# A decoder layer on eight cores: the order of the first norms, the strip, the masks and tile A's tail

**Trace summary.** One profiled execution on the slowest core, in us unless ns is written; L12 is line 12 of the kernel. 1 busy time (PEld: TensorE's weight loads), 2 busy tenths in 40 slices (PEclk: granted clock), 3 DMA queues, 4 the chain that ended last, 5 costly groups with the idle time before them and its releaser, 6 DMA issues.

```text
span 59.9 us, 1503 instructions; the slowest of 8 cores (57.9 to 59.9 us)
## 1 busy us (share of the span) xinstructions
PE 51.0 (85%) x514; PEld 40.0 (67%) x514; DVE 42.7 (71%) x183; ACT 36.5 (61%) x97; POOL 22.6 (38%) x51
## 2 busy tenths in 40 slices
PE   0899799959859999899799699999999499999920
PEld 0897576849629594757456456967888189978910
DVE  0058824899999799999999999995578765412120
ACT  0815998999968286483915807769535694530810
POOL 5808440699095708530065340147005503300000
PEclk9999999999999999999999999999999995589999
DMA  0696511788990899778975300000000000000011
GB/s 0 173 220 169 226 38 5 129 111 113 161 92 0 139 320 227 94 113 141 224 261 226 131 3 11 0 0 0 0 0 0 0 5 11 0 0 0 0 44 44
DMA packets 6348, 5.14 MB, mean 86 GB/s; under 512 B 450, under 2 KB 5954, under 8 KB 6340
## 3 DMA queue, kind: packets, MB, share of 16 engines
q1 hardware_dynamic: 6052, 4.83, 40.5%
q10 hardware_dynamic: 288, 0.21, 1.1%
HBM read 4.85 MB, written 0.19 MB: 84 GB/s over the span
## 4 chain that ended last, share of the span: by engine, by line
PE 40%; DVE 28%; issue 9%; POOL 8%; DMA 6%; ACT 4%; ACTq 1%; POOLq 0%; DVEq 0%
DVE zbuf L761 11%; DMA small<-in_small 6%; DVE zbuf L798 6%; PE bank L1225 5%; POOL q_m L344 4%; PE bank L1083 4%; PE bank L1040 4%; PE bank L1242 3%; DVE zbuf L749 3%; PE bank L1095 3%; PE bank L1154 3%; POOL probT L352 2%; PE bank L1065 2%; DVE zbuf L793 1%; PE bank L1111 1%
## 5 line engine op out<-in xcount | busy, mean ns | idle before, releaser
L546 ACT ACTIVATE probT<-bank 128x512 f32<-128x512 f32 x17 | 9.6, 594 | 1.8 <-PE bank L1083 1.8
L352 POOL TENSOR_SCALAR_AFFINE_SELECT probT<-probT 128x512 f32<-128x512 f32 x7 | 5.0, 714 | 13.5 <-ACT probT L546 13.5
L1083 PE MATMUL bank<-ident,zbuf 128*128 128x128 f32 x68 | 9.7, 281 | 0.3
L1083 PEld LDWEIGHTS bank<-ident,zbuf 128*128 128x128 f32 x68 | 7.3, 141 | 2.4 <-issue 1.1
L971 PE MATMUL bank<-ident 128*128 128x128 f32 x34 | 6.6, 352 | 1.7 <-POOL ident L299 1.7
L971 PEld LDWEIGHTS bank<-ident 128*128 128x128 f32 x34 | 5.8, 259 | 1.8 <-POOL ident L299 1.7
L561 ACT COPY o_sb<-bank 128x256 f32<-128x256 f32 (+1 forms) x7 | 2.3, 328 | 7.3 <-PE bank L1146 3.9
L749 DVE CUSTOM_DVE_ANT_0 zbuf<-bank,gate 128x128 f32<-128x128 f32 x28 | 6.2, 284 | 0.7 <-PE bank L1060 0.7
L761 DVE CUSTOM_DVE_ANT_0 zbuf<-bank,gate,m_xb 128x384 f32<-128x384 f32 x12 | 6.7, 606 | 0.0
L463 ACT ACTIVATE gate<-range_ax,neg_v,small 128x256 f32<-128x256 f32 x12 | 6.3, 598 | 0.0
L793 DVE SCALAR_TENSOR_TENSOR zbuf<-zbuf,m_ax 128x512 f32<-128x512 f32 x8 | 5.7, 756 | 0.1
(11 more groups left out here) (185 smaller groups left out, 112.6 us busy)
## 6 DMA issues: line engine op xcount, KB each, us to landing
gate<-strip_scratch SPq DMA_DIRECT2D x8, 256.0 KB, 11.3
gate_near<-strip_scratch SPq DMA_DIRECT2D x1, 512.0 KB, 6.6
w2T<-in_w2T SPq DMA_DIRECT2D x1, 512.0 KB, 9.8
w<-in_w SPq DMA_DIRECT2D x1, 512.0 KB, 8.5
side<-in_side SPq DMA_DIRECT2D x1, 448.0 KB, 5.6
wproj<-in_proj SPq DMA_DIRECT2D x1, 192.0 KB, 3.7
side<-in_side SPq DMA_DIRECT2D x1, 174.0 KB, 5.0
res<-in_rows ACTq DMA_DIRECT2D x1, 128.0 KB, 3.0
```

The costliest lines, as they stand in the source:

```text
L352: pool.affine_select(out=own, in_=own, compare_op=ALU.is_ge, fill=0.0, base=0, pattern=[[0, R], [1, P]], channel_multiplier=-1).then_inc(p ...
L546: nc.scalar.activation(probT[:, u % 2, k * 512:(k + 1) * 512], bank_of_turn(n), ACT.Exp).then_inc(exped, 1)
L1083: last = mm(bank_of_turn(n)[:, r * P:(r + 1) * P], zbuf[:, u % ZBUFS, at:at + P], ident[:, :], start=(r == 0), stop=(r == R - 1), is_trans ...
```

**Old kernel.**

| what | value |
|---|---|
| median of 3 runs | 61.82 us (61.79 to 63.47) |
| the profiled execution | 61.61 us |
| its span on the slowest core | 59.9 us (57.9 to 59.9 on the eight) |
| PE, DVE, ACT, POOL busy | 51.0, 42.7, 36.5, 22.6 us |
| granted clock, mean | 0.971 on cores 2 and 7, 0.999 to 1.000 on the others |

**Task.**

```python
def attn(x, Wq, Wk, Wv, Wo, bo, w, v):               # x (4, 512, 128), 16 heads of 8
    R = jnp.abs(pos[:, None] - pos[None, :])
    R_hat = (1 + exp(v)) / (1 + exp(v - w * R))        # one gate per head and distance
    scores = relu(q @ k.T) * R_hat                     # then causal mask
    attn = softmax(scores / sqrt(8))
    return (attn @ val) @ Wo + bo
def xattn(ctx, q):                                     # one head, 77 context rows
    return softmax((q Wq.T + bq) @ (ctx Wk.T).T / sqrt(128)) @ (ctx Wv.T + bv) @ Wo.T + bo
def ffn(x):                                            # 8 experts, each with fixed rows
    xa = (layernorm(x) * ln_scale + ln_bias) @ attn_w.T + attn_b + layernorm-input
    h = gelu(xa @ w1[e] + b1[e]); eo = h @ w2[e] + b2[e]
    return gelu(eo @ next_w.T + next_b)
x = x + attn(layernorm(x)); x = x + xattn(ctx, layernorm(x)); x = x + ffn(layernorm(x))
```

**Change tried.** At the start VectorE adds the epsilon that GpSimd added, the first norm goes ahead of the head constants and the second ahead of the scaled query weights; ScalarE makes the strip first, and the sync engine writes it ahead of the loads of `side` and `row`; TensorE turns the second half of the rows ahead of the first key projection, and makes unit 0's scores ahead of the second one. The causal matrix that TensorE added to the last two transposes of unit 7 is gone, and GpSimd masks all four parts of unit 7. A's context, its normalisation, attention output and logits stand one unit earlier. At the end three of four chunks of `w2n_products(1, ...)` stand ahead of B's `xprob_turn`, and the products of tile A are spread around B's last norm.

```diff
-    WARM = {"start": 10, "turn": 2}
+    WARM = {"start": 9, "turn": 1}
-        A_AT = {"context": (5, "early"), "context_sum": (6, "mid"), "context_turn": (6, "early"),
-                "context_copy": (6, "early"), "attn_out": (6, "end"), "xscore": (6, "end")}
+        A_AT = {"context": (4, "early"), "context_sum": (5, "mid"), "context_turn": (5, "early"),
+                "context_copy": (5, "early"), "attn_out": (5, "end"), "xscore": (5, "end")}
...
             sp.dma_start(wproj[:, :], proj).then_inc(ld_proj, 16)
+
+            sp.wait_ge(strip_ready, 1)
+            sp.dma_start(strip_dram.rearrange("g (c n) -> (g c) n", n=STRIP_COLS), strip_e[:, :]
+                         ).then_inc(strip_written, 16)
             sp.dma_start(side[:, LATE_MATS * D:], side_in[:, LATE_MATS * D:]).then_inc(ld_context, 16)
             sp.dma_start(side[:, 0:LATE_MATS * D], side_in[:, 0:LATE_MATS * D]).then_inc(ld_side, 16)
             sp.dma_start(row_sb[:, :], row_in).then_inc(ld_row, 16)
-            sp.wait_ge(strip_ready, 1)
-            sp.dma_start(strip_dram.rearrange("g (c n) -> (g c) n", n=STRIP_COLS), strip_e[:, :]
-                         ).then_inc(strip_written, 16)
...
 # GpSimd
-                link(pool.tensor_scalar(rstd[:, ts], mv[:, ts, 1], LN_EPS, 1.0, ALU.add, ALU.mult))
                 pool.tensor_tensor(rstd[:, ts], rstd[:, ts], mhalf[:, ts], ALU.pow).then_inc(ln_rstd, 1)
...
-                    pool.wait_ge(shifted, shifts_before(6))
+                    pool.wait_ge(shifted, shifts_before(5))
...
             mask_prob(3)
+            stage("context", 0)
             mask_prob(4)
-            stage("context", 0)
             mask_prob(5)
             mask_prob(6)
             merge_b()
             stage("attn_rstd", 0)
-            for r in range(MASKED_LATE):
+            for r in range(R):
                 mask_last_prob(r)
...
 # ScalarE: strip_e, gate (0, 0), normT copy, gates (0, 1) and (0, 2), k_copy(0),
 #   gates (0, 3), (1, 0), (1, 1), copies of q, k_copy(1), gates (1, 2), (1, 3)
-            for r in range(3):
-                make_gate(0, r)
+            nc.scalar.activation(strip_e[:, :], dist, ACT.Sigmoid, bias=neg_v[:, H:H + 1],
+                                 scale=small[:, SM_SW:SM_SW + 1]).then_inc(strip_ready, 1)
+            make_gate(0, 0)
...
 # VectorE
-                last.then_inc(ln_stats, 1)
+                link(last)
+                ts = slice(2 * f, 2 * f + 2)
+                dve.tensor_scalar(rstd[:, ts], mv[:, ts, 1], LN_EPS, None, ALU.add).then_inc(ln_stats, 1)
...
+            first_norm(0)
             dve.wait_ge(head_sigmoid, 1)
...
-            first_norm(0)
+            first_norm(1)
             dve.wait_ge(ld_proj, 16)
...
-            first_norm(1)
...
 # TensorE
-                if not late:
-                    pe.wait_ge(causal_ready, 2)
-                    last = mm(bank_of_turn(n)[:, 2 * P:3 * P], ident_b[:, :], causal_b[:, :], start=False, stop=True)
...
             keep_warm(3, WARM["turn"])
+            turn_rows(1)
             pe.wait_ge(ld_proj, 16)
             pe.wait_ge(normT_act, 1)
             project_k(0)
             pe.wait_ge(wq_ready, 1)
-            turn_rows(1)
...
+            scores(0)
             project_k(1)
-            scores(0)
...
             out_b_product()
+            w2n_products(1, (0, 1, 2))
             stage("xprob_turn", 1)
             stage("xattn", 0)
             stage("xout", 1)
             next_bias(0)
             up(0, (0, 1, 2, 3))
-            w2n_products(1, (0, 1, 2, 3))
+            w2n_products(1, (3,))
+            next_bias(1)
+            next_product(0, (0,))
             stage("fnorm_turn", 1)
-            next_bias(1)
+            next_product(0, (1,))
             stage("xattn", 1)
-            next_product(0, (0, 1))
+            next_product(0, (2, 3))
             up(1, (0, 1, 2, 3))
-            next_product(0, (2, 3))
             next_product(1, (0, 1, 2, 3))
```

More of the change, by code:

```diff
@@ L9 @@
 F32 = mybir.dt.float32
-BF16 = mybir.dt.bfloat16
 CORES = 8
@@ L71, in decoder_program @@
     ACT_UNITS = 3
-    MASKED_LATE = 2
-    WARM = {"start": 10, "turn": 2}
+    WARM = {"start": 9, "turn": 1}
     with ExitStack() as ctx:
@@ L97, in decoder_program @@
         ident = sb("ident", [P, P])
-        ident_b = sb("ident_b", [P, P], BF16)
-        causal_f = sb("causal_f", [P, P])
-        causal_b = sb("causal_b", [P, P], BF16)
         ones_row = sb("ones_row", [1, P])
@@ L188, in decoder_program @@
             sem(n) for n in ("ld_proj", "ld_small", "ld_context", "ld_side", "ld_row", "ld_w1", "ld_w2"))
-        ident_zero, ident_ready, consts_ready, range_ready, causal_ready = (
-            sem(n) for n in ("ident_zero", "ident_ready", "consts_ready", "range_ready", "causal_ready"))
+        ident_zero, ident_ready, consts_ready, range_ready = (
+            sem(n) for n in ("ident_zero", "ident_ready", "consts_ready", "range_ready"))
         v_negated, head_sigmoid, mask_ready, strip_ready, strip_written = (
@@ L295, in _ @@
             pool.memset(ones_row[:, :], 1.0)
-            pool.memset(causal_f[:, :], 0.0).then_inc(ident_zero, 1)
             pool.memset(mhalf[:, :], -0.5).then_inc(consts_ready, 1)
@@ L309, in link @@
                 pool.wait_ge(pool_step, steps_done[0])
[L311 to L316, removed]
             def first_rstd(f):
@@ L321, in first_rstd @@
                 pool.wait_ge(ln_stats, f + 1)
-                link(pool.tensor_scalar(rstd[:, ts], mv[:, ts, 1], LN_EPS, 1.0, ALU.add, ALU.mult))
                 pool.tensor_tensor(rstd[:, ts], rstd[:, ts], mhalf[:, ts], ALU.pow).then_inc(ln_rstd, 1)
+            pool.wait_ge(consts_ready, 1)
             first_rstd(0)
@@ L464, in make_gate @@
                                      scale=small[:, SM_W + g:SM_W + g + 1]).then_inc(gate_made, 1)
-            for r in range(3):
-                make_gate(0, r)
+            nc.scalar.activation(strip_e[:, :], dist, ACT.Sigmoid, bias=neg_v[:, H:H + 1],
+                                 scale=small[:, SM_SW:SM_SW + 1]).then_inc(strip_ready, 1)
+            make_gate(0, 0)
             act.wait_ge(normT_psum, 1)
             nc.scalar.copy(normT[:, 0:2 * P], bank[:, NORM_BANK[0], 0:2 * P]).then_inc(normT_act, 1)
-            nc.scalar.activation(strip_e[:, :], dist, ACT.Sigmoid, bias=neg_v[:, H:H + 1],
-                                 scale=small[:, SM_SW:SM_SW + 1]).then_inc(strip_ready, 1)
-            make_gate(0, 3)
+            for r in (1, 2):
+                make_gate(0, r)
             def k_copy(f):
@@ L480, in _ @@
             k_copy(0)
-            for r in range(3):
+            make_gate(0, 3)
+            for r in range(2):
                 make_gate(1, r)
@@ L487, in _ @@
             k_copy(1)
-            make_gate(1, 3)
+            for r in (2, 3):
+                make_gate(1, r)
             for r in range(R):
@@ L1091, in turn_last @@
                 pe.wait_ge(shifted, shifts_before(LAST) + r + 1)
-                late = r < MASKED_LATE
                 for k in range(3):
@@ L1095, in turn_last @@
                     last = mm(bank_of_turn(n)[:, k * P:(k + 1) * P], zbuf[:, LAST % ZBUFS, at:at + P], ident[:, :],
-                              start=(k == 0), stop=(late and k == 2), is_transpose=True)
-                if not late:
-                    pe.wait_ge(causal_ready, 2)
-                    last = mm(bank_of_turn(n)[:, 2 * P:3 * P], ident_b[:, :], causal_b[:, :], start=False, stop=True)
+                              start=(k == 0), stop=(k == 2), is_transpose=True)
                 last.then_inc(turned, 1)
@@ L1107, in first_values @@
                     if k == 2:
-                        pe.wait_ge(prob_masked, LAST + MASKED_LATE)
+                        pe.wait_ge(prob_masked, UNITS + R - 2)
                     for r in range(R - 1):
@@ L1119, in last_values @@
                 for k in range(3):
+                    if k == 2:
+                        pe.wait_ge(prob_masked, UNITS + R - 1)
                     at = r * 3 * P + k * P
```

**Forecast.** The prediction saw a ScalarE-fed start, a middle paced by VectorE and an end set by TensorE and small steps around it. Sum: 61.82 - 0.2 + 0.2 - 0.9 = 60.9 us, range 60.0 to 61.8.

**After the run.** Run time went up by 4.0%.

The changed kernel took 63.5 us (median of 4 executions, 63.4 to 63.67), the kernel before 61.8 us in the same session; the ratio is 1.040, 95% interval 1.034 to 1.046. The ratio is of the fast executions alone, without those of a slower state that any kernel has in some executions; the medians of all executions are 1.7 us, or 2.7%, apart. The forecast of 60.9 us was wrong, in its direction too.

What follows compares the result with a forecast made beforehand.

Steps and rivals of the forecast that it cites:

- the start: Up to ScalarE's first exponential: scores of unit 0 about 0.5 us sooner, but ScalarE almost without pause; 0.2 us gained.
- the middle: Where VectorE sets the pace: 1.0 us of TensorE work leaves, against VectorE's 0.7 us wait and later masks; 0.2 us lost.
- the end: Three of four chunks of the second expert's weight product move into idle time before B's cross probabilities; 0.9 us gained.
- VectorE's stand: After unit 5's gates, done at 30.04 us, VectorE waits 0.7 us for A's context, there near 30.8 us.
- TensorE's relief: After 34 us, A's turn, attention output and logits, about 1.0 us of TensorE, leave the crowded stretch.
- The masks: Two more GpSimd masks of 0.27 us, behind the power of A's norm, stand in front of the last values.
- a stand of over 1.5 us: Strongest way to the other side: context's three steps also hold back unit 4's mask; the time ends at 62.3 us.
- a context that comes in time: In the middle, A's context is there when VectorE asks for it; the time is 60.2 us.

**Why the prediction was wrong.**

The main cause of the loss: A's context, the merged attention output of tile A, was asked for one unit earlier than it can be made. VectorE sets the pace of the middle. In the changed kernel it finished the gates of unit 5 and stood idle for 1.34 us, on other cores up to 1.65 us, until GpSimd had `ctx_all`, and then did 0.5 us of normalisation there instead of in unit 6. The scores of unit 7 followed those of unit 6 by 5.80 us instead of 3.99. With the context alone moved, in the kernel before, the time was 63.6 us, against 61.82 us; with the context alone put back in the changed kernel it was 61.63 us, against 63.5 us, and the distance was 3.99 us again. With the order kept and the context made from data that were there in time, the stand was gone and the distance was 4.69 us.

The forecast had three terms. Measured against them, on one core of each kernel at the full clock: the start, 0.2 us gained, was 0.11 us lost at unit 6's scores; the middle, 0.2 us lost, was 1.55 us lost from there to the turn of B's cross probabilities; the end, 0.9 us gained, was 0.38 us gained. A further 0.45 us lies outside the span.

**The start (forecast: 0.2 us gained): wrong.** The argument was that ScalarE works without pause up to its first exponential, so little could be gained. It is right that ScalarE sets this stretch, but the new order made it longer. With unit 0's scores ahead of the second key projection, ScalarE waited 0.50 us for the keys, and six gates instead of five stood behind that copy. The exponential came 0.66 us later, while VectorE's first gate came 0.59 us sooner. The start alone made the median span of cores at full clock 0.5 us longer; on the two cores compared the delay had shrunk to 0.34 us at unit 3's scores and to 0.11 us at unit 6's. The step that failed is counting ScalarE's work and not its order.

**VectorE's stand (forecast: 0.7 us): the mechanism was right, the size was half.** The forecast had the context ready at 30.8 us; it was ready at 31.58 us on the core compared. The forecast let it begin after the turn of unit 3's output with a short copy. ScalarE does an exponential of unit 4 before that copy: in the kernel before, on core 1, the turn began at 28.79 us and the copy at 29.53 us.

```profile
28.79 0.27 PE L1163 MATMUL bank<-ident,o_sb 128*128 128x128 f32 x1
...
29.05 0.59 ACT L546 ACTIVATE probT<-bank 128x512 f32<-128x512 f32 x1
29.53 0.23 ACT L572 COPY ctx_ax<-bank 128x72 f32<-128x72 f32 x1
```

A step that waits for a copy must be timed by the place of the copy in that engine's order.

**TensorE's relief (forecast: 1.0 us, which with the masks was to leave only 0.2 us lost): wrong, and this is the step that turned the sign.** The forecast counted about 1.0 us of TensorE's matmuls that leave the end of unit 6 as gained, and set it against VectorE's stand; with nothing for it the sum would have been 61.9 us. The matmuls gave nothing back in the changed kernel: A's attention output and logits now stand directly ahead of unit 7's scores. This is TensorE in the changed kernel, on core 3:

```profile
30.33 0.93 PE L1054 MATMUL bank<-kT,q_m 32*128 32x384 f32 x8 [0.36 <-DVE m_b L750]
...
35.19 0.39 PE L1169 MATMUL bank<-res_bo,ident 128*128 128x128 f32 x2
35.41 0.39 PE L1171 MATMUL bank<-side,cnormT 128*128 128x128 f32 x2
35.64 0.34 PE L1173 MATMUL bank<-xkey,res_boT 128*128 128x77 f32 x2
35.82 0.39 PE L1174 MATMUL bank<-wo_key,cnormT 128*128 128x77 f32 x2
36.13 0.93 PE L1054 MATMUL bank<-kT,q_m 32*128 32x384 f32 x8
...
41.38 0.41 PE L1141 MATMUL bank<-probT,v_all 128*9 128x128 f32 x8 [0.68 <-POOL probT L337]
```

VectorE had unit 6's gates done at 35.78 us, so the scores, at 36.13 us, could have begun about 0.3 us sooner; and in unit 7, where the matmuls had stood before, TensorE waited 0.68 us for the mask of unit 6. Of a stand of 1.34 us and the normalisation's 0.5 us, only the 0.5 us came back by the end of the last shift, which was 1.44 us later than before. The forecast left the normalisation's move out; it lost nothing by this, as those 0.5 us came back.

**The masks (forecast: two more of 0.27 us in front of the last values): wrong.** With the masks and the end alone, the last values began 2.47 us after the last shift, against 2.52 us before: the masks find time while the earlier value products run, and the causal product is gone. In the changed kernel the last values did begin 0.22 us later, 2.74 us after the last shift, but not for the masks: with the context alone moved and the masks as before it was 2.78 us, and with the context put back it was 2.47 us.

**The end (forecast: 0.9 us gained): the direction was right, the size under half and the reason wrong.** The forecast held that TensorE sets when B's last norm is turned, from a row of core 7, which was granted half the clock there. On a core at the full clock VectorE's norm sets it: the norm began 2.96 us after the turn of B's probabilities in both kernels, 48.09 to 51.05 us and 49.75 to 52.71 us. So the weight product moved into the idle time didn't by itself bring the norm sooner; it made room for the first of tile A's products ahead of the turn. The gain was in the other part, the products of tile A placed in the waits around that turn: from the turn to the last gelu 4.35 us before and 3.85 us after, of which 0.12 us is lost again, as the turn comes that much later after the norm.

**What the sum left out.** The time exceeds the slowest core's span by 2.1 to 2.3 us in every execution of the changed kernel and by 1.7 to 1.8 us in the kernel before, so about 0.45 us of the 1.7 us between the medians lies outside the span. With the context put back, and with the context ready in time, the excess is still 2.2 us; with only the context moved, only the start, or only masks and end, it is 1.7 to 1.8 us. So it comes with the start and the masks together and not with the context; what makes it is open. Within the span the rest of the change gains nothing: with the context put back the median span of cores at the full clock is 58.2 us, as before, since the cost of the start eats up the gain of the end. The half clock is in the time too, if not in this comparison: in every execution of the changed kernel the slowest core, at 61.2 to 61.4 us, was one that lost the clock for a stretch, while no core at the full clock took over 60.3 us; with the context put back that was so in three of four executions.

**The forecast's two ways out.** One was a stand of over 1.5 us, with unit 4's mask held back by the context, ending at 62.3 us. The stand was indeed the mechanism; it was 1.34 us, the mask came 0.50 us late for TensorE, and the time was still 1.2 us above this. The other was a context that comes in time, for 60.2 us. With the context made ready in time it was 62.76 us, and the median span of cores at the full clock 58.8 us, above the 58.2 us with the context not moved at all. So no gain of the earlier place shows even then.

The low chance given to a loss of over 2% (0.05) rested on one term, the relief on TensorE, that had no row to show that it lay on the path.

**What to carry to other kernels.**

Before a step is moved ahead in the order of the engine that sets the pace, follow its data back through every engine to the last copy, each at its place in its engine's order, and compare with the moment at which the pacing engine will ask. Work moved off one stretch of TensorE is a gain only if it doesn't land ahead of what the pacing engine waits for next. Take the rows for a sum from a core with the full clock throughout, since a row at half the clock makes TensorE look like the limit of a stretch that another engine sets.

**What the runs showed of the hardware.**

VectorE's shift of 128x384 in float32 depends on what GpSimd does beside it. Four of them took 1.40 us with GpSimd almost idle, 1.80 us beside one mask and a small scaling, and 2.25 us beside two GpSimd products, a sum and a mask. The Trainium skill ("SBUF — State Buffer", section "SBUF: two separate sides") says that VectorE, in an operation in a 2-port mode, or in one with two inputs in SBUF against a GpSimd operation that reads SBUF, and GpSimd take a shared pair of ports in turn, the later one standing still. The lengthening by 0.40 and 0.85 us with more work on GpSimd agrees in direction; no run here shows the lock itself, or in which mode the shift runs.

The granted clock fell to half for a stretch of about 3 us on some cores and not on others running the same program. In the changed kernel's profiled execution it was five of eight, between 17 and 22 us; before it was two of eight, between 49 and 53 us. On core 1 of the changed kernel, eight transposes in that stretch took 1.91 us and on core 3, at the full clock, 1.02 us, as the chain of each shows:

```profile
18.71 1.91 PE bank L1072 x8
```

```profile
18.35 1.02 PE bank L1072 x8
```

From VectorE's first gate to unit 3's scores it was 11.09 us on core 1 and 9.62 us on core 3. What decides which core loses the clock these traces don't show: from 16 to 18 us TensorE was busy for 0.96 us on core 1, which lost it, and for 0.87 us on core 3, which kept it. Over all executions, the cores with a mean clock under 0.99 have a median span of 61.15 us in the changed kernel and the others 59.7. They were 12 of 32 core spans there, 17 of 32 with the start alone, 8 of 32 with the context put back and 21 of 48 with the context ready in time. Of the kernels with the old start, it was 26 of 112 in the kernel before, 8 of 32 with the context alone moved, 7 of 40 with only GpSimd's part of it moved, and none of 32 with masks and end alone. The counts lean towards the new start making them more frequent; they also vary from session to session for the same kernel, and it was not tried by itself.
